# Moving the load of x and the store of a finished result to other places in SyncE's list of transfers

## The chip, the cores and the metric

The kernel runs on one core of one Trainium2 chip. The metric is the device time of one execution in microseconds (us), lower is better. The kernel before was timed three times: 526.02, 528.16 and 535.95 us, median 528.16 us. One further execution was recorded by the hardware profiler; its own time is 532.02 us and the span of its instructions is 530.2 us. All rows below are from that execution.

## What is computed

For each of 8 batches there is a matrix of 2048 x 2048 (`adj`, 16 MB in float32) and 2048 x 64 features (`x`, 0.5 MB):

```python
Ws = 0.5 * (W + jnp.swapaxes(W, -1, -2))
A = jax.nn.sigmoid(U @ U.T)
K = Ws * A[None, :, :]
deg = jnp.maximum(K.sum(axis=-1), EPS)
d = jax.lax.rsqrt(deg)
K = K * d[:, :, None] * d[:, None, :]
return w_scale * jnp.einsum('bnm,bmc->bnc', K, x)
...
x = _layernorm(x + _L0_gnn_ref(x, adj, L0_gnn_U, L0_gnn_w_scale), axis=-1)
```

`K` is symmetric, so only blocks on and above the diagonal are formed.

## The kernel before, in words

The 2048 x 2048 matrix is cut in a 4 x 4 grid of blocks of 512 x 512. A **unit** (I, J) with I <= J is one block and its mirror block (J, I). There are 10 units (`UNITS`), 4 of them on the diagonal, and 16 block loads of 1 MB each (`LOADS`), numbered m = 0 to 15; a unit off the diagonal takes two numbers, first the mirror block, then the block itself: units four to ten, (0,1), (2,3), (0,2), (1,3), (0,3), (1,2), (0,0), take loads 3-4, 5-6, 7-8, 9-10, 11-12, 13-14 and 15. Each block load is issued as two transfers of 512 KB (h = 0, 1), each with a semaphore of its own (L566). They go through a ring of four slots, `w_ring`, so load m waits until load m - 4 has been used: a mirror block until TensorE has transposed it (`mirrored`), the other block until VectorE has added it (`summed`).

A unit has four chunks of 128 rows; 40 chunks (c = 0 to 39) or 20 pairs (m0 to m19 in the written order of TensorE) make a batch. For each pair TensorE transposes the mirror block into PSUM (`mirror<-ident,w_ring`, L1061), VectorE adds the block (L675) and multiplies by A (L691) into `s_store`; ScalarE sums the rows (L876), GpSimd the columns (L644). In the step after, TensorE multiplies the stored chunks with the scaled x, once as they are (L1142) and once transposed (L1115, copied by ScalarE at L902, multiplied at L1156).

The loop `all_steps` runs over b = 0 to 9. **Step b** loads and forms batch b, multiplies batch p = b - 1, and finishes batch q = b - 2. TensorE's work of a step stands in a list written by hand (`ORDERS`), in which the transposes of batch b lie among the products of batch p. The work on a finished batch is spread through the step: `scale_y` (VectorE, L733) writes `res`, after chunk 5 of VectorE's list; GpSimd adds x to it (`residual`, L589, counted by `x_added`, after chunk 5), centres it, and multiplies by 1/std (`normalise`, L601, counted by `normed`, after chunk 16). There is one `res` buffer, so `scale_y` of the next batch waits for `out_stored`, the landing of the store. There are two `x_in` buffers: the load of x for batch b overwrites the one that batch b - 2 used and so waits for `x_added`. The first reader of the new x is `scale_x` (L719) in step b + 1, after chunk 5 is added.

SyncE (SP) issues the loads of adj and of x in program order, and what stands first and waits holds back all that is behind. In the kernel before SP issues x of batch b inside load m = 15, behind the wait for the slot. The store of a result (0.5 MB, rows of 256 bytes) is issued by ScalarE (ACT) in `store`, L916, after it has copied tile n = `STORE_AT` = 15, behind a wait for `normed`.

Of the kernel before, what the change touches and what calls it, by code (L numbers as in the profile page):

```python
# [35 lines left out]
B, N, C, R = 8, 2048, 64, 16  # L36
# [10 lines left out]


UNITS = [(2, 2), (1, 1), (3, 3), (0, 1), (2, 3), (0, 2), (1, 3), (0, 3), (1, 2), (0, 0)]
DOUBLED = 3  # L50

# [30 lines left out]
def places():  # L84

    a_at, s_at, at, end = {}, {}, 0, 0
    for u, I, J, k, _, width in CHUNKS:
        a_at[I, J, k] = at
        at += width
        for parity in range(2):  # L90
            if parity == 1 and u >= DOUBLED:
                s_at[1, I, J, k] = s_at[0, I, J, k]
            else:
                s_at[parity, I, J, k] = end
                end += width
    return a_at, s_at, at, end
# [160 lines left out]

MEAN_AT, VARIANCE_AT = 4, 7
RESIDUAL_AT, CENTRE_AT, NORMALISE_AT = 5, 9, 16
SQUARE_AT, ROOT_AT, STORE_AT = 8, 11, 15  # L260

END_TILED = [g for g, (_, tiles) in enumerate(END_GROUPS) if tiles]
END_PLACE = {g: i % 2 if i < 4 else (i - 4) % 3 for i, g in enumerate(END_TILED)}
# [14 lines left out]
    return before[-1] if before else None  # L278


X_LOAD_AT = LOAD_OF[0, 0]
ROWS_LAG = 8

END_PAIR = 0
# [31 lines left out]
def propagate(nc, x, adj, U, w_scale, out):  # L316
    with ExitStack() as ctx:
# [17 lines left out]
        res = sbuf("res", [P, NT, C])  # L335
# [198 lines left out]
        @block.sync  # L534
        def _(sp):
            sp.dma_start(u_in, U.rearrange("(t p) r -> p t r", p=P)).then_inc(u_landed, 16)

            def load_x(b, parity):
                sp.dma_start(x_in[parity][:, :, :], node_rows(x[bass.ds(b, 1), :, :]))\
                    .then_inc(x_landed[parity], 16)  # L540

            def step(b, parity):
                if not has(b, 0):
                    return
                for m, (row, col, u, _) in enumerate(LOADS):
                    before = (m - W_SLOTS) % NL
                    batch_before = b if m >= W_SLOTS else b - 1
                    _, _, unit_before, mirror_before = LOADS[before]
                    for h in range(2):

                        if has(batch_before, 0):
                            if mirror_before:
                                sp.wait_ge(mirrored, batch_before * NP + 2 * unit_before + 2)
                            else:
                                sp.wait_ge(summed, batch_before * NC + KB * unit_before + 2 * h + 2)
                        if m == X_LOAD_AT and h == 0 and has(b, 1):

                            if has(b, 2):
                                sp.wait_ge(x_added, b - 1)
                            load_x(b, parity)
                        first = row * SB + h * 2 * P
                        sp.dma_start(w_ring[:, m % W_SLOTS, 2 * h:2 * h + 2, :],  # L566
                                     node_rows(adj[bass.ds(b, 1), first:first + 2 * P, col * SB:(col + 1) * SB]))\
                            .then_inc(w_landed[m % W_SLOTS][h], 16)
                if not has(b, 1):
                    load_x(b, parity)  # L570

            all_steps(step)
            sp.wait_ge(end_normed, 2)
            first = KB * 3
            sp.dma_start(node_rows(out[bass.ds(B - 1, 1), first * P:(first + KB) * P, :]),
                         end_res[:, first:first + KB, :]).then_inc(end_stored, 16)
            sp.wait_ge(out_stored, 16 * (B - 1))
            sp.wait_ge(end_stored, 16 * 4)
# [72 lines left out]
        def _(dve):  # L651
# [25 lines left out]
            def times_a(b, parity, c):  # L677

                u, I, J, k, _, width = CHUNKS[c]
                dve.wait_ge(summed, b * NC + c + 1)  # L680
                if isinstance(b, int) and b == 0:
                    dve.wait_ge(a_ready, c + 1)
                if k == 0:


                    read = b - (1 if u >= DOUBLED else 2)
                    if due(count := read * NB + UNIT_DONE[I, J]):
                        dve.wait_ge(s_turned, count)
                        dve.wait_ge(naturals_used, read * NC + NATURAL_DONE[I, J])
                at, a0 = S_AT[parity, I, J, k], A_AT[I, J, k]  # L690
                dve.tensor_tensor(row_halves(s_store[:, at:at + width]), mirrored_chunk(parity, c),  # L691
                                  row_halves(a_store[:, a0:a0 + width]), ALU.mult).then_inc(s_ready, 1)
# [143 lines left out]
        def _(act):  # L836
# [126 lines left out]
            def step(b, parity):  # L963
                p, q = b - 1, b - 2
                if not has(b, 1) and has(b, 2):
                    copy_y(q, 1, NB)
                    end_squares_of(1)
                    end_root_of(1)
                    end_store(q, 1)
                    act.wait_ge(end_stored, 16 * 4)  # L970
                    return
                if not has(b, 0):
                    end_step(p, 1 - parity)
                    return
                if not has(b, 1):
                    logistics()
                if has(b, 2):
                    copy_y(q, 0, EVEN_DONE)
                    copy_y(q, 1, NB)
                if has(b, 1):  # L980
                    root_degrees(p)
                order, rows = tensor_order(order_name(b)), 0
                for i, (kind, item) in enumerate(order):
                    if kind == "t":
                        for n, placed in GROUPS[item][1]:
                            copy_back(p, 1 - parity, n, placed, GROUPS[item][1][-1][0])
                            if n == SQUARE_AT and has(b, 2):
                                squares_of(q)
                            if n == ROOT_AT and has(b, 2):
                                root_variance(q)  # L990
                            if n == STORE_AT and has(b, 2):
                                store(q)
                    if has(b, 1) and (kind == "t" or (kind, item) == ("s", 0)):
                        multiplied = [ring_before("pair", m) for what, m in order[:i] if what == "m"]
                        ready = max((n + 1 for what, n, earlier in multiplied if what == "pair" and not earlier), default=0)
                        for c in range(2 * rows, NC if kind == "s" else 2 * ready):
                            sum_row(b, parity, c)
                        rows = max(rows, ready)
                    if (kind, item) == ("s", 0):
                        copy_column_sums(b, parity)  # L1000
                if b == B - 1:
                    for c in range(2 * rows, NC):
                        sum_row(b, parity, c)
# [245 lines left out]
```

## Time and profile before

| What | Kernel before |
|---|---|
| time, median of three | 528.16 us (526.02 to 535.95) |
| the profiled execution: time, span | 532.02 us, 530.2 us |
| TensorE busy | 456.5 us, 86% |
| VectorE busy | 409.9 us, 77% |
| ScalarE, GpSimd busy | 345.5 us, 338.3 us |
| chain that ended last, by engine | PE 55%, DMA 24%, ACT 6%, DVE 6%, issue 5%, SP queue 4% |
| transfers | 143.71 MB, mean 271 GB/s |
| block loads | 256 transfers of 512 KB, median 7.4 us from issue to landing |
| loads of x | 8 of 512 KB, median 6.7 us |
| stores of a result by ACT | 7 of 512 KB, median 15.1 us |

Times in rows are us from the start of the span unless they are marked ns. PE is TensorE, DVE is VectorE, ACT is ScalarE, POOL is GpSimd, SP is SyncE; "SPq" and "ACTq" are transfers issued by those engines. Busy time says how much an engine worked, not whether the end of the kernel waited for it; for that one reads the idle time ahead of an instruction and what ended it. The line numbers are those of the kernel before.

### The profile page before, as it was taken

Reading aid. Unit: us, or ns where it says so; the run is one execution under the profiler, and the core shown is the slowest. Engines: PE = TensorE matmul, PEld = TensorE weight load, DVE = VectorE, ACT = ScalarE, POOL = GpSimd, SP = SyncE. Lnnn points to the kernel's source line nnn. Section 1 sums busy time; section 2 is a strip of 40 time slices with the busy share of each in tenths; the row PEclk is TensorE's granted clock in tenths of the full one; section 3 lists DMA queues with packets and bytes.
Section 4 is the critical chain, followed back from the end, with each engine's and each line's share of the span. In section 5 each row is a group of like instructions: output and inputs, shape, how many; then the busy total and the mean of one; then the engine's idle time right before and its main releaser. Section 6 shows DMA issues by size and latency. Waiting matters only on the chain.

```text
span 530.2 us, 14922 instructions
## 1 busy us (share of the span) xinstructions
PE 456.5 (86%) x5680; PEld 242.9 (46%) x5680; DVE 409.9 (77%) x772; ACT 345.5 (65%) x965; POOL 338.3 (64%) x323
## 2 busy tenths in 40 slices
PE   4777689999998799979998899979998899989992
PEld 3434345455454454445454454445444454445540
DVE  4697769778998399878997699869997599854533
ACT  3587748766777558757776757865876567866321
POOL 1288727874788457993878657884699457972110
PEclk9999999999999799999999999999999899989997
DMA  8899978989699968999699968998799968950020
GB/s 266 267 333 380 279 264 292 364 275 351 222 327 329 328 203 267 354 299 373 209 319 322 366 239 273 381 320 299 260 325 330 336 200 284 384 136 1 2 60 21
DMA packets 104983, 143.71 MB, mean 271 GB/s; under 512 B 39376, under 2 KB 39376, under 8 KB 104912
## 3 DMA queue, kind: packets, MB, share of 16 engines
q1 hardware_dynamic: 88736, 138.69, 76.8%
q10 hardware_dynamic: 16176, 4.06, 3.4%
q8 instruction: 45, 0.74, 0.6%
q14 instruction: 26, 0.21, 0.1%
HBM read 138.54 MB, written 4.19 MB: 269 GB/s over the span
## 4 chain that ended last, share of the span: by engine, by line
PE 55%; DMA 24%; ACT 6%; DVE 6%; issue 5%; SPq 4%; DVEq 0%; ACTq 0%
PE y L1142 25%; DMA w_ring<-in_adj_dram 24%; PE mirror L1061 10%; PE y L1156 8%; PE turned L1115 6%; SPq L566 4%; DVE mirror L675 2%; ACT summed_row L876 2%; ACT back L902 1%; PE turned L1074 1%; PE y L1029 1%; ACT y_t L908 1%; DVE x_scaled L719 1%; PE mirror L1134 1%; ACT a_store L883 1%
## 5 line engine op out<-in xcount | busy, mean ns | idle before, releaser
L644 POOL TENSOR_TENSOR colacc<-colacc,s_store 128x512 f32<-128x512 f32 (+2 forms) x232 | 265.3, 1144 | 58.5 <-DVE s_store L691 30.2
L675 DVE TENSOR_TENSOR mirror<-mirror,w_ring 128x512 f32<-128x512 f32 (+1 forms) x320 | 180.9, 611 | 61.0 <-PE mirror L1061 39.7
L1142 PE MATMUL y<-s_store,x_scaled 128*64 128x512 f32 (+3 forms) x640 | 203.9, 559 | 4.1 <-DVE x_scaled L719 4.0
L691 DVE TENSOR_TENSOR s_store<-mirror,a_store 128x512 f32<-128x512 f32 (+1 forms) x320 | 179.2, 602 | 21.6 <-PE y L1142 20.2
L902 ACT ACTIVATE back<-turned 128x512 f32<-128x512 f32 x210 | 116.9, 595 | 111.0 <-PE turned L1115 72.0
L876 ACT ACTIVATE summed_row<-s_store 128x512 uint8<-128x512 f32 (+1 forms) x320 | 176.9, 564 | 0.0
L1156 PE MATMUL y<-back,x_scaled 128*64 128x512 f32 (+3 forms) x504 | 162.3, 535 | 0.0
L1061 PEld LDWEIGHTS mirror<-ident,w_ring 64*128 64x128 f32 x2176 | 89.9, 150 | 144.9 <-issue 62.9
L1061 PE MATMUL mirror<-ident,w_ring 64*128 64x64 f32 x2176 | 114.4, 243 | 38.7 <-DMA w_ring<-in_adj_dram 34.2
L1115 PE MATMUL turned<-ident,s_store 64*128 64x64 f32 x1680 | 74.5, 228 | 12.4 <-ACT back L902 12.4
L1142 PEld LDWEIGHTS y<-s_store,x_scaled 128*64 128x64 f32 x640 | 54.8, 140 | 62.8 <-issue 49.0
L1115 PEld LDWEIGHTS turned<-ident,s_store 64*128 64x128 f32 x1680 | 63.5, 143 | 25.8 <-ACT back L902 20.7
L876 ACT ACTIVATION_READ_ACCUMULATOR summed_row<-s_store 128x1 f32 x320 | 63.8, 199 | 0.0
L636 POOL TENSOR_TENSOR colacc<-s_store 128x256 f32<-128x256 f32 x24 | 17.5, 729 | 51.3 <-DVE s_store L691 51.3
L1156 PEld LDWEIGHTS y<-back,x_scaled 128*64 128x64 f32 x504 | 42.5, 137 | 14.0 <-issue 11.5
L589 POOL TENSOR_TENSOR res<-res,x_in 128x1024 f32<-128x1024 f32 x7 | 16.6, 2367 | 9.5 <-DVE res L733 9.5
L1029 PE MATMUL y<-back 16*128 16x512 f32 (+1 forms) x40 | 20.7, 1092 | 1.5 <-ACT a_store L883 1.5
L1156 PE MATMUL y<-a_store,x_scaled 128*64 128x512 f32 (+3 forms) x72 | 21.1, 524 | 0.0
L883 ACT ACTIVATE a_store<-y 128x512 f32<-128x512 f32 (+1 forms) x20 | 10.4, 573 | 15.5 <-PE y L1029 9.8
L601 POOL TENSOR_TENSOR res<-res,rstd 128x1024 f32<-128x1024 f32 x7 | 13.4, 1911 | 10.1 <-ACT rstd L912 10.1
L1029 PE MATMUL turned<-back 16*128 16x512 f32 (+2 forms) x40 | 17.3, 922 | 0.0
L940 ACT ACTIVATE a_store<-mirror 128x512 f32<-128x512 f32 x16 | 8.6, 601 | 11.3 <-PE mirror L1134 11.3
(73 smaller groups left out, 212.3 us busy)
## 6 DMA issues: line engine op xcount, KB each, us to landing
w_ring<-in_adj_dram SPq DMA_DIRECT2D x256, 512.0 KB, 7.4
x_in<-in_x_dram SPq DMA_DIRECT2D x8, 512.0 KB, 6.7
out_dram<-res ACTq DMA_DIRECT2D x7, 512.0 KB, 15.1
out_dram<-w_ring ACTq DMA_DIRECT2D x3, 128.0 KB, 2.6
res<-in_L_gnn_U_dram SPq DMA_DIRECT2D x1, 128.0 KB, 4.1
out_dram<-w_ring SPq DMA_DIRECT2D x1, 128.0 KB, 2.3
w_col<-in_L_gnn_w_scale_dram ACTq DMA_DIRECT2D x1, 0.5 KB, 3.3
```

Source lines behind the costliest of these rows:

```text
L566: sp.dma_start(w_ring[:, m % W_SLOTS, 2 * h:2 * h + 2, :], node_rows(adj[bass.ds(b, 1), first:first + 2 * P, col * SB:(col + 1) * SB]))\
L636: pool.tensor_tensor(acc, chunk0[:, width0 - width:width0], chunk, ALU.add)\
L644: pool.tensor_tensor(acc, acc, chunk, ALU.add).then_inc(cols_added, 1)
L675: dve.tensor_tensor(chunk, chunk, row_halves(w_blocks(m, k, col0 // P, KB)), ALU.add).then_inc(summed, 1)
L691: dve.tensor_tensor(row_halves(s_store[:, at:at + width]), mirrored_chunk(parity, c), row_halves(a_store[:, a0:a0 + width]), ALU.mult).the ...
L876: act.activation(summed_row[:, SB * (c % 2):SB * (c % 2) + width], s_store[:, at:at + width], ACT.Copy, accum_out=row_sums[:, KB * I + k, ...
L902: act.activation(row_halves(back[:, back_slot(parity, n), 0:width]), half_blocks(turned[:, :, at:at + width // 2]), ACT.Copy).then_inc(bac ...
L1029: pe.matmul(logit_bank(c)[:, 0:width], u_t[r, row0:row0 + P], u_t[r, J * SB + col0:J * SB + SB], start=True, stop=True).then_inc(a_logits, 1)
L1061: last = pe.transpose(banks[:, h, at:at + H], w_ring[row_half(h), load % W_SLOTS, j, P * k:P * k + P], ident[row_half(h), row_half(h)])
L1115: last = pe.transpose(turned[:, h, to:to + H], s_store[row_half(h), at:at + P], ident[row_half(h), row_half(h)])
L1142: pe.matmul(y[lane(J), J % 2, P * block0:SB], x_scaled[:, KB * I + k, :], s_store[:, at:at + SB - P * block0], start=first[J] == ("natural ...
L1156: product = pe.matmul(y[lane(I), I % 2, 0:P * blocks], x_scaled[:, KB * J + k, :], tile[:, into:into + P * blocks], start=first[I] == ("ba ...
```

## The change

Three things are edited. The load of x of batch b is issued at the first load of the sixth unit (m = 7) instead of m = 15, and now ahead of the wait for that load's slot. The store of a result is taken from ScalarE and given to SyncE: SP issues the store of batch b - 3 in step b ahead of load m = 4 (the second load of the fourth unit), so a step later than ScalarE did; the store of batch 5 follows the last step. The batch that is finished last but one (6) is still stored by ScalarE in the end stage, and the last one as before. Third, the set of units whose chunks have two buffers is written as a set of names instead of a count; it holds the same three units, the first three of `UNITS`.

```diff
-DOUBLED = 3
+DOUBLED = {(1, 1), (2, 2), (3, 3)}
...
-X_LOAD_AT = LOAD_OF[0, 0]
+X_LOAD_AT, STORE_LOAD_AT = min(LOAD_OF[UNITS[5]], LOAD_OF[UNITS[5][::-1]]), LOAD_OF[UNITS[3]]
...
+            def store(q):
+                sp.wait_ge(normed, q + 1)
+                sp.dma_start(node_rows(out[bass.ds(q, 1), :, :]), res[:, :, :]).then_inc(out_stored, 16)
+
...
+                    if m == STORE_LOAD_AT and has(b, 3):
+                        store(b - 3)
+                    if m == X_LOAD_AT and has(b, 1):
+                        if has(b, 2):
+                            sp.wait_ge(x_added, b - 1)
+                        load_x(b, parity)
                     for h in range(2):
...
-                        if m == X_LOAD_AT and h == 0 and has(b, 1):
-                            if has(b, 2):
-                                sp.wait_ge(x_added, b - 1)
-                            load_x(b, parity)
...
             all_steps(step)
+            store(B - 3)
...
-                            if n == STORE_AT and has(b, 2):
-                                store(q)
```

The first place is SP's list in step 3, between load m = 1 and load m = 8. `w_ring<-in_adj_dram` are the block loads, two rows to a load; `x_in` is x, `out_dram<-res` the store. Before:

```order
L566 DMA w_ring<-in_adj_dram 128x2x512 [waits mirrored] x2
L566 DMA w_ring<-in_adj_dram 128x2x512 [waits summed] x10
L566 DMA w_ring<-in_adj_dram 128x2x512 [waits mirrored] x2
L566 DMA w_ring<-in_adj_dram 128x2x512 [waits summed] x2
L566 DMA w_ring<-in_adj_dram 128x2x512 [waits mirrored] x2
```

In the changed kernel the same place reads:

```order
L566 DMA w_ring<-in_adj_dram 128x2x512 [waits mirrored] x2
L566 DMA w_ring<-in_adj_dram 128x2x512 [waits summed] x4
L544 DMA out_dram<-res 128x16x64 [waits normed]
L566 DMA w_ring<-in_adj_dram 128x2x512 [waits summed] x6
L539 DMA x_in<-in_x_dram 128x16x64 [waits x_added]
L566 DMA w_ring<-in_adj_dram 128x2x512 [waits mirrored] x2
L566 DMA w_ring<-in_adj_dram 128x2x512 [waits summed] x2
L566 DMA w_ring<-in_adj_dram 128x2x512 [waits mirrored] x2
```

The ten transfers of loads 2 to 6 now have the store behind the fourth and x behind the tenth. The second place is the end of the batch in SP's list, loads 11 to 15, before:

```order
L566 DMA w_ring<-in_adj_dram 128x2x512 [waits mirrored] x2
L566 DMA w_ring<-in_adj_dram 128x2x512 [waits summed] x2
L566 DMA w_ring<-in_adj_dram 128x2x512 [waits mirrored] x2
L566 DMA w_ring<-in_adj_dram 128x2x512 [waits summed] x2
L539 DMA x_in<-in_x_dram 128x16x64 [waits x_added,mirrored]
L566 DMA w_ring<-in_adj_dram 128x2x512
L566 DMA w_ring<-in_adj_dram 128x2x512 [waits mirrored]
```

Here x went out between the wait for load 15's slot and load 15 itself; in the changed kernel load 15 follows load 14 directly. The third place is ScalarE's list where the store was, before:

```order
L902 ACTIVATE back<-turned 128x2x4x64 [waits back_used,s_turned] x2
L876 ACTIVATE summed_row,row_sums<-s_store 128x512 [waits s_ready,row_added_up] x2
L902 ACTIVATE back<-turned 128x2x4x64 [waits back_used,s_turned] x2
L916 DMA out_dram<-res 128x16x64 [waits normed]
L902 ACTIVATE back<-turned 128x2x4x64 [waits back_used,s_turned] x2
```

In the changed kernel the transfer and its wait are gone and the copies stand in a row:

```order
L903 ACTIVATE back<-turned 128x2x4x64 [waits back_used,s_turned] x2
L877 ACTIVATE summed_row,row_sums<-s_store 128x512 [waits s_ready,row_added_up] x2
L903 ACTIVATE back<-turned 128x2x4x64 [waits back_used,s_turned] x4
L877 ACTIVATE summed_row,row_sums<-s_store 128x512 [waits s_ready,row_added_up] x2
L903 ACTIVATE back<-turned 128x2x4x64 [waits back_used,s_turned] x2
```

What moved is only the issue of the two kinds of transfer; no instruction of TensorE, VectorE or GpSimd changes its place.

## Rows read from the trace of the kernel before

**Rows 1.** Chain that ended last, in order of time; start, us, what.
```profile
307.42 0.70 DVE x_scaled L719
```

**Rows 2.** Windows from one scaling of x to the next; stretch, length, busy, PEclk, DMA share, GB/s.
```profile
128.70:190.60 61.90, 54.44 (x698) 29.22 (x700) 49.46 (x94) 41.13 (x117) 42.91 (x40) 0.94 0.88 293
190.60:248.90 58.30, 52.28 (x700) 27.97 (x702) 49.53 (x94) 41.05 (x117) 42.96 (x40) 1.00 0.91 305
...
307.40:365.40 58.00, 52.28 (x700) 27.98 (x702) 49.46 (x94) 41.06 (x117) 42.96 (x40) 1.00 0.91 311
365.40:426.10 60.70, 53.77 (x700) 28.65 (x700) 49.60 (x94) 41.16 (x117) 42.94 (x40) 0.97 0.89 297
```

**Rows 3.** Waits of TensorE in these windows, from 128.7 on; us, times, longest.
```profile
PE mirror L1061 <- DMA w_ring<-in_adj_dram: 5.1, 4, 3.0
...
PE mirror L1061 <- DMA w_ring<-in_adj_dram: 3.7, 4, 1.2
...
PE mirror L1061 <- DMA w_ring<-in_adj_dram: 3.9, 4, 1.3
...
PE mirror L1061 <- DMA w_ring<-in_adj_dram: 3.4, 4, 1.4
...
PE mirror L1061 <- DMA w_ring<-in_adj_dram: 3.5, 2, 2.6
PE mirror L1061 <- DVE s_store L691: 1.1, 1, 1.1
...
PE mirror L1061 <- DMA w_ring<-in_adj_dram: 2.7, 4, 1.0
```

**Rows 4.** Timeline of TensorE, three of step 5's four waits for loads.
```profile
339.42 0.59 PE L1061 MATMUL mirror<-ident,w_ring 64*128 64x64 f32 x12 [0.41 <-DMA w_ring<-in_adj_dram]
345.37 0.59 PE L1061 MATMUL mirror<-ident,w_ring 64*128 64x64 f32 x12 [0.56 <-DMA w_ring<-in_adj_dram]
...
353.33 0.52 PE L1061 MATMUL mirror<-ident,w_ring 64*128 64x64 f32 x10 [1.40 <-DMA w_ring<-in_adj_dram]
```

**Rows 5.** Windows of step 5, columns as in Rows 2.
```profile
300.00:309.00 9.00, 7.92 (x124) 4.68 (x122) 8.18 (x23) 6.97 (x22) 2.99 (x6) 1.00 1.05 378
309.00:318.00 9.00, 9.00 (x108) 4.15 (x105) 8.70 (x19) 4.12 (x13) 7.03 (x8) 1.00 0.53 181
318.00:332.00 14.00, 12.72 (x190) 7.10 (x188) 13.18 (x22) 11.24 (x33) 10.86 (x9) 1.00 0.83 273
332.00:338.00 6.00, 6.00 (x82) 3.14 (x80) 5.39 (x10) 4.78 (x14) 5.43 (x5) 1.00 1.09 368
338.00:344.00 6.00, 5.59 (x80) 2.93 (x76) 4.76 (x9) 5.32 (x15) 5.42 (x5) 1.00 1.06 401
```

**Rows 6.** DMA queue, kind: packets, MB, share of 16 engines (q10 is ScalarE's).
```profile
q10 hardware_dynamic: 16176, 4.06, 3.4%
```

**Rows 7.** Line L916, the seven stores by ScalarE.
```profile
DMA to landing us min/median/max: 3.8/15.1/16.5
```

**Rows 8.** Line L566 at 343.5: load 15's first half, issued behind x.
```profile
L566 SPq DMA_DIRECT2D w_ring<-in_adj_dram x1: 4372/4372/4372, 343.5 to 343.5; - x1
```

**Rows 9.** Line L566 at 338.7: load 14's second half.
```profile
L566 SPq DMA_DIRECT2D w_ring<-in_adj_dram x1: 477/477/477, 338.7 to 338.7; - x1
...
DMA to landing us min/median/max: 9.4/9.4/9.4
```

**Rows 10.** Line L566 at 300.4: load 3's second half, ahead of the store's new place.
```profile
L566 SPq DMA_DIRECT2D w_ring<-in_adj_dram x1: 368/368/368, 300.4 to 300.4; - x1
...
DMA to landing us min/median/max: 7.3/7.3/7.3
```

**Rows 11.** Line L566 at 315.9: load 6's second half, ahead of x's new place.
```profile
L566 SPq DMA_DIRECT2D w_ring<-in_adj_dram x1: 368/368/368, 315.9 to 315.9; - x1
```

**Rows 12.** Timelines of VectorE and of GpSimd in step 5: scale_y and residual.
```profile
309.23 1.22 DVE L733 TENSOR_TENSOR res<-mirror,d_scale 128x1024 f32<-128x1024 f32 x1
...
310.52 2.37 POOL L589 TENSOR_TENSOR res<-res,x_in 128x1024 f32<-128x1024 f32 x1 [0.17 <-DVE res L733]
```

More of the change, by code:

```diff
@@ L90, in places @@
         for parity in range(2):
-            if parity == 1 and u >= DOUBLED:
+            if parity == 1 and (I, J) not in DOUBLED:
                 s_at[1, I, J, k] = s_at[0, I, J, k]
@@ L259 @@
 RESIDUAL_AT, CENTRE_AT, NORMALISE_AT = 5, 9, 16
-SQUARE_AT, ROOT_AT, STORE_AT = 8, 11, 15
+SQUARE_AT, ROOT_AT = 8, 11
 END_TILED = [g for g, (_, tiles) in enumerate(END_GROUPS) if tiles]
@@ L683, in times_a @@
                 if k == 0:
-                    read = b - (1 if u >= DOUBLED else 2)
+                    read = b - (2 if (I, J) in DOUBLED else 1)
                     if due(count := read * NB + UNIT_DONE[I, J]):
```

## The prediction

> **What bounds the kernel now.** I read the chain that ended last first, to find a mark that returns once a step: the scaling of x by VectorE, which stands in the chain at 307.42 [rows 1]. With windows cut from one such mark to the next I get the length of a step, TensorE's busy time in it, and its clock [rows 2]. Two steps with the granted clock at 1.00 last 58.3 and 58.0 us, with the same 52.28 us of TensorE work in each. VectorE works 49.5 us of them, ScalarE 41, GpSimd 43, the transfers hold a share of 0.91. So TensorE is the fullest engine, but it stands idle 58.3 - 52.3 = 6.0 us a step.
>
> The waits of TensorE in the same windows say what a large part of this idle time is [rows 3]: 3.4 to 3.9 us in an undisturbed step are waits of the transposes of a fresh block for its load. If I take these waits off the step, 58.3 - 3.7 = 54.6 and 58.0 - 3.4 = 54.6. The same number twice says that they add straight to the step: nothing else fills in when they are short. They do not lie all over the step. In step 5 the first is at 339.4 and the last at 353.3 [rows 4], in the pairs of the last three units.
>
> The windows of step 5 tell why they lie there [rows 5]. From 309 to 318 the 16 DMA engines are busy for a share of 0.53, and from 318 to 332 for 0.83; then it is 1.09 and 1.06 (packets overlap, so full is a little over 1). The store by ScalarE goes out at the start of the full stretch, and x in the middle of it, ahead of load 15, for which TensorE waits longest (1.40 us). From 300 to 309 the share is again 1.05: this is the queue that x's turn has left behind, loads 0 to 3 of the next batch.
>
> **The store leaves the full stretch.** ScalarE's queue moved 16,176 packets in 3.4% of the span [rows 6]: 18.0 us, and by 2,048 packets a store (2,048 rows of 256 bytes) that is 18.0 / 7.9 = 2.3 us of all 16 engines for each. In the full stretch this is 2.3 us by which every later block load lands late. TensorE's first two waits in step 5 are 0.41 and 0.56 us, 1.0 us together [rows 4]; 2.3 us is more than both, so they go. The last two, 3.4 - 1.0 = 2.4 us, wait for load 15, and here x comes in.
>
> **x leaves it too.** When x is issued, the transfer behind it is held at the issue: load 15's first half took 4.37 us to issue [rows 8], where its neighbours take 0.4 to 0.5 [rows 9, 11]. Without x load 15 is issued 4.4 us earlier, at 343.1 and 343.6. It is then bound by the queue. The half before it landed at 338.7 + 9.4 = 348.1 [rows 9]; less the store's 2.3, 345.8; then two halves of 512 KB at 401 GB/s [rows 5], 1.3 us each, so the second lands at 348.4. TensorE, with its four waits of 3.4 us gone, would want it at 353.33 - 3.4 = 349.9. Slack 1.5 us. All four waits of a step should therefore go.
>
> **What the new places cost.** *x at load 7.* SP reaches it behind load 6, issued at 315.9 [rows 11]. Its wait for GpSimd's residual is over at 310.52 + 2.37 = 312.9 [rows 12], so it costs nothing. Behind it in SP's list stand all later loads, 7 and 8 first. x's packets are as many as a store's: 2.3 us from below, 4.4 us from above if SP is held as long as at the old place. The idle share around the place is 9 x 0.47 = 4.2 us before 318 and 14 x 0.17 = 2.4 us after [rows 5]; I take the cost as hidden. If that cover is gone, loads 9 to 14 are late by up to 2.2 us, and TensorE's waits of pairs 14 to 18 come back.
>
> *The store at load 4.* SP reaches it behind load 3's second half, issued at 300.4; `normed` is a step old, so there is no wait. That half landed at 307.7 [rows 10]. The store's packets lie behind it and need 2.3 us: landing at 310.0. VectorE's `scale_y` writes the buffer and starts at 309.23 [rows 12]; it waits for that landing. That would be a stall of 0.8 us, with VectorE's chunks 6 and on, the residual on GpSimd and TensorE's pair 4 queued behind it. But the 7.3 us of load 3 hold the queue that x has left behind. Without x the same half should land in 4 to 5 us, and the store in 6.5 to 7.5, against 309.23 - 300.8 = 8.4 us that are there. Bounds on the landing from issue: 3.8 us (the last store, alone on the DMA engines) and 16.5 us [rows 7]. I take 7. Load 4 is held up to 4.4 us, issued by 305.2 and with 7.3 us to land there by 312.5. It is needed for chunk 12; VectorE has ended `scale_y` at 310.5 and then has six chunks at 49.5 / 40 = 1.2 us [rows 2], until about 317. It is hidden.
>
> *ScalarE* loses an issue and a wait; with 41 us of work in a step of 58 [rows 2] that is worth nothing. *The set of doubled units* names the same units: no address changes.
>
> **The sum.** TensorE's waits for loads from step 2 on [rows 3]: 5.1 + 3.7 + 3.9 + 3.4 + 3.5 + 2.7 = 22.3 us. The wait of 1.1 us put down to VectorE ended, like its neighbours, when load 15 landed; 23.4 us. Step 1, which has no store, I leave out. I give back 1.4 us for rests of waits and small stalls: gain 22.0 us. Against the profiled execution, 532.0 - 22.0 = 510.0 us. Two of its steps are longer for another reason: TensorE's own work took 54.44 and 53.77 us instead of 52.28, at granted clocks of 0.94 and 0.97 [rows 2], so at the lower level for a part of it, and both steps have the longest single waits, 3.0 and 2.6 us. If the waits go these falls should go too: 2.2 + 1.5 = 3.7 us, 506.3. The median of the three runs is 3.9 us under the profiled one, about these falls; 528.2 - 22.0 = 506.2. Both ways lead to **506 us**.
>
> **One rule against it.** The windows show that ScalarE's store took its share from the block loads, 1.09 at 332 to 338, so it already ran on the same engines [rows 5]. The Trainium skill (DMA: Bandwidth & Descriptors, Issuing engines are not separate DMA queues) says that transfers started by any engine interleave on the same 16 DMA engines, and that issuing from several saves only the sequencer's time. By that rule the change of queue gains nothing and costs SP the issue; what can gain is the change of time alone. The trace agrees with the first half. If nothing were gained by the store's part, about 1.0 us of each step's waits would stay, and the time would be 506 + 6 = 512.
>
> **The rivals.** *Half of it comes back (0.17).* SP is held the full 4.4 us at load 7, loads 7 and 8, else issued at 318 to 321, go out 2.2 us late, and the DMA engines have no time to make it up. For it: at 318 to 332 the share is already 0.83. Against: 4.2 us of idle just before. Price up to 2.2 us in each of six steps: 506 + 13 = 519; with half of it, 512.
>
> *No change to be measured (0.10).* The waits only move: TensorE is kept by the ring of four slots, not by the bandwidth. For it: the full share at 300 to 309 is due to slots coming free in a bunch. Against: the transfers of a step hold 0.91 x 58.3 = 53 us of share [rows 2]; at the full stretch's 1.07 that is 50 us, under 54.6. Result 522 to 530.
>
> *Slower: `scale_y` waits for the store (0.07).* If the store on SP's queue lands as ScalarE's did, 15.1 us after issue [rows 7], it is 300.8 + 15.1 = 315.9, a stall of 6.7 us in steps 3 to 7: 33 us, 506 + 33 = 539. It decides from a stall of 22 / 5 = 4.4 us on, a landing 12.8 us after issue. For it: half of the seven stores took 15.1 us or more. Against: those shared the engines with a separate full queue; here the store has only what was queued ahead of it. The Trainium skill (DMA: Bandwidth & Descriptors, Anatomy of one DMA) says completion can be surprisingly delayed when the target is HBM; the lone store's 3.8 us does not show much of it.
>
> **How the numbers follow.** The first case, waits gone, has 0.66 and its own range is 500 (all of 23.4 us, a clock that never falls, from the fastest run 526.0 less some more at the end) to 512. The range of 8 in 10 takes in the second case to its end: 500 to 518. A measurement of this kernel can tell about 2% from no change, here 517.6 us. Faster by over 2%: 0.66 + 0.13 of the second case = 0.79; within 2%: 0.04 + 0.10 = 0.14; slower: 0.07.
>
> **What would show it.** Steps from scaling to scaling of 54.5 to 55.5 us; TensorE's waits for loads after step 2 under 5 us in total; DMA share above 0.7 in the stretch that had 0.53; x landed before load 7 with SP held no more than 3 us; no gap ahead of `scale_y` from the store's landing; the store landed 6 to 8 us after issue. A gap ahead of `scale_y`, or waits of TensorE that now lie at pairs 10 to 14, would make the prediction wrong.

## The result, and the profile after

The changed kernel takes **508.67 us** (median of four runs, 507.56 to 510.44); the kernel before, in four runs beside it, 529.46 us. The ratio is 0.9631, with a 95% interval from 0.9565 to 0.9698. The profiled execution took 507.88 us against 532.02 before: 24.1 us less, where its own sum had forecast 532.0 - 506.3 = 25.7. Times are medians of all runs; the ratios and intervals leave out runs in a slower state with a lower granted clock, to which the profiled execution of the kernel before (532.02 us) belongs, so the part of the clock in the account below is that of this one execution.

The page of the changed kernel: the span, the busy time of the engines, the granted clock of TensorE in 40 slices, and the chain by engine and by line:

```profile
span 506.1 us, 14916 instructions
PE 450.1 (89%) x5680; PEld 240.4 (48%) x5680; DVE 409.3 (81%) x772; ACT 344.4 (68%) x965; POOL 338.0 (67%) x323
...
PEclk9999999999999999999999999999999999999997
...
PE 30%; DMA 15%; ACT 3%; DVE 2%; issue 2%; SPq 1%; ACTq 0%; DVEq 0%
PE y L1141 14%; DMA w_ring<-in_adj_dram 11%; PE y L1155 6%; PE mirror L1060 5%; DMA out_dram<-res 4%; PE turned L1114 4%; SPq L566 1%; PE mirror L1133 1%; ACT back L903 1%; ACT summed_row L877 1%; ACT y_t L909 1%; DVE x_scaled L720 0%; PE turned L1133 0%; DVE s_store L692 0%; DVE mirror L676 0%
```

TensorE's own work fell by 6.4 us, 456.5 to 450.1, with the same 5680 matmuls: before the last slice the clock no longer drops in any slice. The block loads held 24% of the chain before and hold 11% now. The chain after covers little more than half of the span, so I take its shares as a hint only.

Windows from one scaling of x to the next, steps 2 to 7, columns as in [rows 2]:

```profile
125.50:181.30 55.80, 52.13 (x702) 28.01 (x701) 49.52 (x95) 40.98 (x117) 42.93 (x40) 1.00 0.93 312
181.30:236.80 55.50, 52.36 (x700) 28.09 (x700) 49.27 (x95) 40.87 (x117) 42.89 (x40) 1.00 0.93 319
236.80:292.50 55.70, 52.26 (x700) 27.98 (x700) 49.36 (x94) 40.89 (x117) 42.91 (x40) 1.00 0.96 325
292.50:348.90 56.40, 52.26 (x700) 27.98 (x702) 49.33 (x94) 40.97 (x117) 42.95 (x40) 1.00 0.94 318
348.90:405.00 56.10, 52.27 (x700) 28.04 (x700) 49.50 (x94) 40.92 (x117) 42.89 (x40) 1.00 0.94 320
405.00:461.20 56.20, 52.41 (x718) 28.65 (x716) 46.47 (x86) 42.04 (x120) 41.11 (x36) 1.00 0.72 241
sum 335.70, PE 313.70 PEld 168.75 DVE 293.45 ACT 246.67 POOL 255.68; mean PE 52.28 PEld 28.12 DVE 48.91 ACT 41.11 POOL 42.61
```

And the same sum over the same six steps before, 128.7 to 484.8:

```profile
sum 356.10, PE 318.59 PEld 170.62 DVE 293.47 ACT 247.25 POOL 255.87; mean PE 53.10 PEld 28.44 DVE 48.91 ACT 41.21 POOL 42.64
```

TensorE's waits over these six steps in the changed kernel (us, times, longest); before they were 23.4 us [rows 3]:

```profile
PE mirror L1060 <- DMA w_ring<-in_adj_dram: 5.6, 10, 0.9
...
PE turned L1073 <- issue: 1.5, 2, 0.8
PE mirror L1060 <- DVE s_store L692: 0.6, 1, 0.6
```

This closes the account to 0.2 us. The six steps lost 356.1 - 335.7 = 20.4 us: 23.4 - 6.2 = 17.2 of waits for loads, 318.59 - 313.70 = 4.9 of TensorE's own work at the granted clock, less 1.5 of a wait that was not there before (L1073). (The 6.2 count the wait of 0.6 us put down to VectorE, as the 23.4 count one of 1.1.) Of the other 3.7 us of the span, 3.2 came ahead of step 2. And the step without the waits for loads and at L1073 is what the prediction took it to be: 55.8 - 0.6 - 0.8 = 54.4, then 54.8, 54.7, 54.6 and 54.6.

Two stretches of step 5, which now lies 15 us earlier; compare with those from 309 and from 318 in [rows 5]:

```profile
294.00:303.00 9.00, 9.00 (x106) 4.16 (x104) 8.73 (x19) 4.15 (x13) 7.03 (x8) 1.00 0.75 248
303.00:316.00 13.00, 11.72 (x170) 6.36 (x170) 12.68 (x21) 10.53 (x31) 9.94 (x8) 1.00 0.97 312
```

The slack stretch, share 0.53 before, is filled to 0.75, and the next one from 0.83 to 0.97. Two of SyncE's transfers shortly before them, the store and the load behind it (start, us at the issue), then the stores of the whole run (min/median/max in ns, and landing in us):

```profile
285.15 0.47 SPq L544 DMA_DIRECT2D out_dram<-res  x1
...
286.85 4.09 SPq L566 DMA_DIRECT2D w_ring<-in_adj_dram  x1
```

```profile
L544 SPq DMA_DIRECT2D out_dram<-res x6: 467/470/478, 173.8 to 442.4; - x6
...
DMA to landing us min/median/max: 6.7/7.3/7.9
```

The store itself is issued in 0.47 us; the block load behind it is held 4.09 us. The store lands at 285.15 + 7.6 = 292.8, and the chain of waits goes straight through it:

```profile
285.15 7.61 DMA out_dram<-res
292.75 0.04 DVEq L732
292.79 0.42 DVE x_scaled L720
```

That looks like VectorE waiting for the store, but its timeline shows no idle time ahead of `scale_y`:

```profile
293.25 1.15 DVE L692 TENSOR_TENSOR s_store<-mirror,a_store 128x512 f32<-128x512 f32 x2
294.32 1.22 DVE L734 TENSOR_TENSOR res<-mirror,d_scale 128x1024 f32<-128x1024 f32 x1
```

Only its sequencer stood at the wait, while the engine still worked on what had been issued. `scale_y` came 1.6 us after the landing; in the other steps 1.0 to 2.0 us.

### The profile page after: what moved, and what is told of

It reads as the page before. It is cut to its first block, busy times and chain, and to the rows that moved or that the text cites. A ratio compares the mean times of both kernels' runs of the same rounds, so it can differ in the third digit from the quotient of the medians.

```text
span 506.1 us, 14916 instructions
## 1 busy us (share of the span) xinstructions
PE 450.1 (89%) x5680; PEld 240.4 (48%) x5680; DVE 409.3 (81%) x772; ACT 344.4 (68%) x965; POOL 338.0 (67%) x323
## 4 chain that ended last, share of the span: by engine, by line
PE 30%; DMA 15%; ACT 3%; DVE 2%; issue 2%; SPq 1%; ACTq 0%; DVEq 0%
PE y L1141 14%; DMA w_ring<-in_adj_dram 11%; PE y L1155 6%; PE mirror L1060 5%; DMA out_dram<-res 4%; PE turned L1114 4%; SPq L566 1%; PE mirror L1133 1%; ACT back L903 1%; ACT summed_row L877 1%; ACT y_t L909 1%; DVE x_scaled L720 0%; PE turned L1133 0%; DVE s_store L692 0%; DVE mirror L676 0%
## 5 line engine op out<-in xcount | busy, mean ns | idle before, releaser
L1141 PE MATMUL y<-s_store,x_scaled 128*64 128x512 f32 (+3 forms) x640 | 200.1, 545 | 4.1 <-DVE x_scaled L720 4.0
L692 DVE TENSOR_TENSOR s_store<-mirror,a_store 128x512 f32<-128x512 f32 (+1 forms) x320 | 179.2, 602 | 14.4 <-PE y L1141 13.0
L1114 PE MATMUL turned<-ident,s_store 64*128 64x64 f32 x1680 | 73.3, 226 | 12.4 <-ACT back L903 12.4
L1114 PEld LDWEIGHTS turned<-ident,s_store 64*128 64x128 f32 x1680 | 62.2, 140 | 25.9 <-ACT back L903 20.7
L1028 PE MATMUL y<-back 16*128 16x512 f32 (+1 forms) x40 | 20.7, 1093 | 1.5 <-ACT a_store L884 1.5
```

Source lines behind the costliest of these rows:

```text
L1028: pe.matmul(logit_bank(c)[:, 0:width], u_t[r, row0:row0 + P], u_t[r, J * SB + col0:J * SB + SB], start=True, stop=True).then_inc(a_logits, 1)
L1114: last = pe.transpose(turned[:, h, to:to + H], s_store[row_half(h), at:at + P], ident[row_half(h), row_half(h)])
L1141: pe.matmul(y[lane(J), J % 2, P * block0:SB], x_scaled[:, KB * I + k, :], s_store[:, at:at + SB - P * block0], start=first[J] == ("natural ...
```

## Experiments

Diffs stand against the kernel before for the first, else against the changed kernel. Each ratio is to the kernel before, with its 95% interval. The kernels ran in three sets ("calls" in the expectations), each on one chip beside the same runs of the kernel before: 530.1, 528.01 and 529.26 us. The first four experiments are the first set. TensorE's waits for GpSimd appear in rows as "turned ... <- issue"; why is told below. "Six steps" are steps 2 to 7 of the profiled execution, from scaling of x to scaling of x.

**x alone.** x goes to its new place; ScalarE stores as before.

```diff
-X_LOAD_AT = LOAD_OF[0, 0]
+X_LOAD_AT = min(LOAD_OF[UNITS[5]], LOAD_OF[UNITS[5][::-1]])
...
+                    if m == X_LOAD_AT and has(b, 1):
+                        if has(b, 2):
+                            sp.wait_ge(x_added, b - 1)
+                        load_x(b, parity)
                     for h in range(2):
```

> The kernel before with the load of x moved to load 7; the store stays with ScalarE at its old time. My theory (both moves take work out of a full stretch of the DMA engines, and each is worth its own waits): the waits for load 15 go, the two ahead of it, about 1.0 us a step, stay at least in part. Time 511 to 517 us. Rival (x alone carries the gain): as the changed kernel, 507 to 510. Rival (the store alone carries it): 524 or more.

512.25 us, ratio 0.9687 [0.9615, 0.9759]. The waits for loads in five steps (130.4 to 410), and one at the transposes of load 11, behind the store of ScalarE:

```profile
PE mirror L1055 <- DMA w_ring<-in_adj_dram: 7.4, 14, 1.4
...
218.95 0.59 PE L1055 MATMUL mirror<-ident,w_ring 64*128 64x64 f32 x12 [0.40 <-DMA w_ring<-in_adj_dram]
```

So x is most of the gain, 530.1 - 512.25 = 17.9 us. Of the 16 waits for loads left in six steps, 8.2 us, fifteen lie at loads 11 to 15, which come after ScalarE's store. But the six steps are as short as in the changed kernel, where they take 335.70 us:

```profile
sum 335.91, PE 313.00 PEld 168.01 DVE 293.75 ACT 247.28 POOL 255.67; mean PE 52.17 PEld 28.00 DVE 48.96 ACT 41.21 POOL 42.61
```

The span is 4.2 us longer than the changed kernel's, and 3.7 of that lies in the first full step (60.6 us after 56.9), in which neither kernel has a store.

**The store alone.** The store at its new place, x back inside load 15.

```diff
-X_LOAD_AT, STORE_LOAD_AT = min(LOAD_OF[UNITS[5]], LOAD_OF[UNITS[5][::-1]]), LOAD_OF[UNITS[3]]
+X_LOAD_AT, STORE_LOAD_AT = LOAD_OF[0, 0], LOAD_OF[UNITS[3]]
```

> The changed kernel with the load of x back inside load 15. My theory: the first two waits of a step go, load 15 lands 2.3 us earlier and TensorE comes 1.0 us earlier for it, so about 1.1 us of 2.4 stays; and because the queue that x leaves behind is back at 300 to 309, the store lands about when scale_y wants it, a stall of 0 to 1 us in five steps. Time 513 to 520 us. Rival (store alone carries the gain): 507 to 510. Rival (x alone carries it): 524 or more.

530.78 us; the four runs are 522.28, 530.08, 531.47 and 533.2, so no gain is to be seen, and one of some us isn't ruled out. Two of five steps, and the waits for loads in all five:

```profile
127.20:186.10 58.90, 53.65 (x702) 28.57 (x700) 49.49 (x94) 41.00 (x117) 42.98 (x40) 0.97 0.89 293
...
244.80:305.00 60.20, 54.85 (x702) 29.50 (x700) 49.50 (x95) 41.03 (x117) 42.97 (x40) 0.94 0.92 307
```

```profile
PE mirror L1060 <- DMA w_ring<-in_adj_dram: 14.7, 13, 2.0
```

The waits fell, as expected: 14.7 us (15.9 with one of 1.2 put down to VectorE) against 20.7 in five steps before. But those that are left gather at load 15, behind x, in single waits of up to 2.0 us. And the clock was at 0.94 to 0.97 in all five steps, for a part of each at the lower level of 1.2 GHz, so that TensorE's work took 53.6 to 54.9 us instead of 52.3: 8.3 us more over the five, against 3.6 in the same steps before. In this execution 4.8 us fewer waits stand against 4.7 us more for the clock; the five steps took 297.3 us after 297.4. The expectation missed this. That the edit brings the falls of the clock isn't shown, though the granted clock of its four runs, 0.964 to 0.978, is mostly below the 0.973 to 0.984 of the thirteen of the kernel before.

**The store on SyncE at its old time.** x at its new place; SyncE issues the store of batch b - 2 ahead of load 11, about when ScalarE did.

```diff
-                    if m == STORE_LOAD_AT and has(b, 3):
-                        store(b - 3)
+                    if m == STORE_LOAD_AT and has(b, 2):   # STORE_LOAD_AT = 11
+                        store(b - 2)
```

> The changed kernel with the store of batch b - 2 issued by SyncE ahead of load 11 of the same step: about the time at which ScalarE issued it before, but on SyncE's queue. If only the time counts (the store takes 2.3 us of the DMA engines wherever it is issued), this is as x moved alone, within 3 us of e1. If the queue counts, SyncE is held 3 to 4 us at load 11 in the full stretch, each of loads 11 to 15 lands late by that, and it is 6 x 1.5 = 9 us or more slower than e1.

532.54 us (525.26 to 538.05), ratio 1.001 [0.9951, 1.0068]: 20 us over the first experiment by the medians and 17 by the ratios. It differs from it in the queue of one transfer; the first store is issued 22.3 us into its step here and 22.2 there. SyncE's list at that place, and TensorE behind it:

```profile
268.72 0.38 SPq L544 DMA_DIRECT2D out_dram<-res  x1
...
271.32 4.64 SPq L566 DMA_DIRECT2D w_ring<-in_adj_dram  x1
```

```profile
280.75 0.34 PE L1059 MATMUL mirror<-ident,w_ring 64*128 64x64 f32 x4 [2.04 <-DMA w_ring<-in_adj_dram]
```

Load 10's second half landed at 276.2, load 11's first at 280.6: 4.4 us between them, where a half takes 1.3 at full rate, so load 11 is some 3 us late, in the stretch where TensorE waits for the loads. The store itself landed 9.2 us after its issue, sooner than the 15.6 (median) of the first experiment. The six steps take 358.3 us, 22.4 more than there: 13.9 of waits for loads and 8.6 of TensorE's own work, since the clock fell in four of them.

**The store on ScalarE at the new time.**

```diff
-                    if m == STORE_LOAD_AT and has(b, 3):
-                        store(b - 3)
...
+                    if (kind, item) == ("s", 0) and has(b, 2):   # ScalarE's list
+                        store(q)
```

> The changed kernel with the store issued by ScalarE at the end of the same step (ahead of its last row sums), about the time at which SyncE issues it in the changed kernel, but on ScalarE's own queue. If only the time counts: within 2 us of the changed kernel's 508.7. If the queue counts the other way (the store shares the engines with the block loads and lands 13 to 16 us after issue, as ScalarE's did before), scale_y waits for it 4 to 7 us in five steps: 528 to 543 us.

511.42 us, ratio 0.965 [0.9562, 0.9738]. The stores (median to landing) and `scale_y` in one of three steps in which it now waits:

```profile
out_dram<-res ACTq DMA_DIRECT2D x7, 512.0 KB, 10.5
```

```profile
353.90 1.23 DVE L731 TENSOR_TENSOR res<-mirror,d_scale 128x1024 f32<-128x1024 f32 x1 [1.03 <-issue]
```

A store on ScalarE's queue lands 9.8 to 12.6 us after issue in the steps, some of them past `scale_y`; VectorE stands idle there for 3.3 us in all. The six steps take 339.2 us, 3.5 more than in the changed kernel, 1.3 of that in a fall of the clock. In total time the queue is worth 2 to 3 us at the new place, which the intervals don't tell from nothing. The rest of the gain lies in when the two transfers go out.

**The changed kernel again, and its store one load later.** These two are of the second set. The repeat:

> The changed kernel once more, as the base for the three below on the same chip. 507 to 511 us. Its first measurement was 508.7, and x moved alone 512.2, of which about 3.6 us lay in step 1, where the two do not differ; a second base says how much of that is of the execution.

509.42 us, ratio 0.9693 [0.9609, 0.9777]. And the store ahead of load 5 instead of 4:

```diff
-X_LOAD_AT, STORE_LOAD_AT = ..., LOAD_OF[UNITS[3]]
+X_LOAD_AT, STORE_LOAD_AT = ..., min(LOAD_OF[UNITS[4]], LOAD_OF[UNITS[4][::-1]])
```

> The changed kernel with SyncE's store one block load later, ahead of load 5. In the changed kernel the store landed 1.6 us before scale_y began. One block load later means about 3 us later at SyncE, landing about 1 to 2 us after the time at which scale_y would begin: a stall of 1 to 2 us in each of five steps. My theory (scale_y is the deadline, with 1.6 us to spare): 513 to 519 us, with idle time ahead of scale_y in the profile. Rival (the result store has no deadline that matters, since VectorE makes up for it): 508 to 510.

518.98 us, ratio 0.9871 [0.9797, 0.9945]; 9.6 us over its neighbour. `scale_y` stands idle in five steps (us, times, longest), and in one of them TensorE behind it:

```profile
DVE res L734 <- issue: 11.4, 5, 2.7
```

```profile
243.93 1.23 DVE L734 TENSOR_TENSOR res<-mirror,d_scale 128x1024 f32<-128x1024 f32 x1 [2.38 <-issue]
...
245.21 0.65 PE L1060 MATMUL mirror<-ident,w_ring 64*128 64x64 f32 x14 [1.84 <-DVE res L734]
```

The deadline of the slower rival is real: with 11.4 us of stall the kernel is 9.6 us slower. The changed kernel passes it with 1 to 2 us to spare.

**Neither transfer.** x is loaded for the first batches only; six stores are left out, and so is VectorE's wait for them. It is of the second set.

```diff
-                    if m == X_LOAD_AT and has(b, 1):
+                    if m == X_LOAD_AT and b == 1:
...
-            store(B - 3)
```

> The changed kernel without the loads of x from batch 2 on (x of the batches 0 and 1 is used again) and without the stores of batches 0 to 5, and without the wait for them: what is left out is that data, so its time is the floor for any place of these transfers. My theory: an undisturbed step is 54.6 us and the changed kernel's waits for loads from step 2 on are 6.2 us, so 502 to 505. Rival (block loads alone keep TensorE waiting, the two kinds of transfer cost nothing any more): 507 to 509.

508.32 us (505.93 to 513.63), ratio 0.9658 [0.9561, 0.9755], after 509.42 us and 0.9693 of the changed kernel in this set, where 502 to 505 was expected. Its six steps take 333.3 us, the repeat's 334.2, and five of the six agree to 0.1 us. So at their new places the two transfers cost at most about 1 us in the six steps, and something else sets the step. One step, its neighbours' waits (181.6 to 348.3), and the place at the end of the batch:

```profile
181.60:237.10 55.50, 52.15 (x700) 28.04 (x702) 49.43 (x95) 40.99 (x117) 42.92 (x40) 1.00 0.87 304
```

```profile
PE mirror L1053 <- DMA w_ring<-in_adj_dram: 1.7, 3, 0.8
...
PE turned L1066 <- issue: 1.5, 3, 0.7
```

```profile
286.43 1.32 POOL L640 TENSOR_TENSOR colacc<-colacc,s_store 128x256 f32<-128x256 f32 x2
...
287.85 1.07 PE L1066 MATMUL turned<-colacc,ones 128*32 128x512 f32 x8 [0.47 <-issue]
```

L1066 (L1073 in the changed kernel, L1074 before) is the first matmul on GpSimd's column sums of the batch. It starts 287.85 - (286.43 + 1.32) = 0.10 us after GpSimd's last addition. The same two rows of the kernel before are 1.0 us apart, and without idle time; those of the changed kernel 0.1 us:

```profile
300.09 1.34 POOL L644 TENSOR_TENSOR colacc<-colacc,s_store 128x256 f32<-128x256 f32 x2
...
302.44 1.06 PE L1074 MATMUL turned<-colacc,ones 128*32 128x512 f32 x8
```

```profile
286.12 1.33 POOL L645 TENSOR_TENSOR colacc<-colacc,s_store 128x256 f32<-128x256 f32 x2
...
287.55 1.06 PE L1073 MATMUL turned<-colacc,ones 128*32 128x512 f32 x8 [0.70 <-issue]
```

GpSimd had 1.0 us of slack at this place; with most of the waits for loads gone it is the last to arrive. That is a reading, so it was tried:

**GpSimd with less to do.** `normalise` works on the first 64 of 1,024 elements of each partition.

```diff
-pool.tensor_tensor(res[:, :, :], res[:, :, :], by_row(rstd), ALU.mult)
+pool.tensor_tensor(res[:, 0:1, :], res[:, 0:1, :], by_row(rstd)[:, 0:1, :], ALU.mult)
```

> The changed kernel with GpSimd's normalise cut to the first 64 of 1,024 elements of each partition (batches 0 to 6 are not normalised beyond them); order, waits and semaphores are the same. In the changed kernel GpSimd's last column sum ends 0.1 us before TensorE's column sums (L1073) in several steps, where it was 1.0 us before, and TensorE has idle times of 0.4 to 0.9 us there. New theory: the steps stop at 55.5 to 55.7 us, and not at 54.6, because GpSimd's column sums have become the last to arrive; with about 1.8 us less of work for it a step these idle times go, and it is 503 to 507 us, 1.5 to 5 us under the changed kernel in this call. Rival (the steps stop there because of the loads): the same time as the changed kernel.

This and all below are of the third set, but for the one with x one load earlier. 509.6 us, ratio 0.9649 [0.9595, 0.9703]; the changed kernel in the same set:

> The changed kernel as the base of this call, with nothing edited: 507 to 511 us.

509.79 us, ratio 0.9659 [0.9609, 0.9709]. In total time the two don't differ, and the expectation missed. In the steps they do:

```profile
69.90:130.40 60.50, 54.80 (x700) 28.70 (x702) 44.53 (x89) 39.90 (x116) 36.90 (x37) 0.97 0.88 300
130.40:185.40 55.00, 52.20 (x700) 27.94 (x700) 49.30 (x95) 40.92 (x117) 41.28 (x40) 1.00 0.91 311
```

```profile
93.19 0.59 PE L1060 MATMUL mirror<-ident,w_ring 64*128 64x64 f32 x12 [3.52 <-DMA w_ring<-in_adj_dram]
```

GpSimd does 1.6 us less a step; no idle time is left at L1073, and the steps from the second on are 55.0 to 55.7 us. The six steps take 331.8 us against 335.1 in the changed kernel of the same set; 1.3 of the 3.3 us are the waits at L1073, and 1.2 are shorter waits for loads. But its first full step took 60.5 us instead of 58.6: a wait of 3.52 us for load 7, behind x, and right after it a fall of the clock. So GpSimd's part, up to 0.5 us a step, is seen in the steps of one execution and not in the total.

**x alone, again.** The first experiment beside the changed kernel once more.

> x moved alone, again. Theory: with GpSimd as the bound of a step after x has moved, the store's move is worth 0 to 0.5 us a step, so this is within 3 us of the changed kernel in the same call. Rival (the store's move is worth what I took, 1.0 us a step): 6 us more than the changed kernel.

512.7 us, ratio 0.9693 [0.9637, 0.9748]: 2.9 us over the changed kernel of its set. The first time the distance was 512.25 - 508.67 = 3.6 us, over different sets. The intervals overlap, and the steps show less: six steps take 336.2 us here and 335.1 in the changed kernel of the set, and 335.9 and 335.7 the first time. TensorE's waits for loads are shorter by about 2 us with the store moved, 6.2 and 5.7 us after 8.2 and 7.9, but its waits for GpSimd are longer, 1.5 and 1.3 us after 0.1 and 0.4. So the part of the store is 0 to 3 us, and 0.2 and 1.1 in the steps in which there is one.

**x one load earlier.** x ahead of load 6, in the second set.

```diff
-X_LOAD_AT, STORE_LOAD_AT = min(LOAD_OF[UNITS[5]], LOAD_OF[UNITS[5][::-1]]), LOAD_OF[UNITS[3]]
+X_LOAD_AT, STORE_LOAD_AT = LOAD_OF[UNITS[4]], LOAD_OF[UNITS[3]]
```

> The changed kernel with x ahead of load 6's place in the list instead of load 7's. The residual ends at about the time SyncE gets there, so it waits little, and the DMA engines have nothing but one block load in flight then. If x at load 7 delays loads 7 and 8 (waits of pair 10 of 0.2 to 0.8 us in three steps, and VectorE's waits for loads): 506 to 508. If the holding of load 6 costs as much: 508 to 511.

507.16 us, ratio 0.9657 [0.9557, 0.9756], against 509.42 in its set; the intervals overlap, and the two profiled executions are alike, 506.85 and 506.84 us. The waits at the transposes of load 7 are gone. The first full step is 1.2 us shorter, the six behind it are 1.3 us longer.

**x one load earlier, and the squares one copy later.** `SQUARE_AT` 9 instead of 8 lets ScalarE copy for TensorE before it squares.

```diff
-SQUARE_AT, ROOT_AT = 8, 11
+SQUARE_AT, ROOT_AT = 9, 11
```

> x ahead of load 6, and ScalarE's squares one copy later (SQUARE_AT 9 in place of 8), so that TensorE doesn't wait 1.3 us for the second copy of a group. If GpSimd is the last to arrive in the step, TensorE's time won there isn't kept: 505 to 509 us, as x at load 6 was (507.2). If TensorE's own chain still sets the step: 500 to 503.

**505.46 us**, ratio 0.9576 [0.9527, 0.9624], the fastest of all, 4.3 us under the changed kernel of its set; each of its six runs is below each of the other's. TensorE's waits over five steps (127 to 405):

```profile
PE turned L1114 <- ACT back L903: 5.0, 10, 0.7
...
PE turned L1073 <- issue: 3.0, 4, 1.2
```

TensorE's waits for ScalarE's copies fell from 9.8 to 5.0 us in five steps, but 1.7 of that came back as waits for GpSimd (3.0 us after 1.3) and 2.1 as waits for loads (6.7 after 4.6), and the steps stayed at 55.4 to 56.0 us. That the steps keep this length whichever of TensorE's other waits is taken away fits GpSimd as their bound. The profiled execution is 1.9 us shorter than the changed kernel's, half of it ahead of the second step; where the rest of the 4.3 lies isn't shown.

## Why the forecast held, and where its steps were off

The forecast was 506 us, the measurement 508.67. Part of this nearness is luck: the sum was over six steps and gave them 25.7 us, of which 20.4 came, and 3.7 us came from the stretches that it left out. By its own steps:

- **The base of a step, 54.6 us.** It held: all steps less their waits give 54.4 to 54.8. What was off is the term of 1.4 us given back for rests of waits. It measured 6.2 us of waits for loads and 1.5 us for GpSimd, so two of the signs it named for itself missed: waits for loads under 5 us, and steps of 54.5 to 55.5 us, which came to 55.5 to 56.4. The prediction subtracted the waits from the step and took it that nothing else fills in, since two steps gave the same number. Both had waits over 3 us; they say nothing of what comes when the waits are gone. GpSimd's 1.0 us of slack stood in the trace of before, and it was not looked at. With it the step comes to about 55.5, which the run without both transfers shows; with less work for GpSimd it fell to 55.0 to 55.7.
- **x leaves the full stretch: all of its waits go.** Right, and by far the largest part: x alone gave 17.9 us, more than the 2.4 us a step, 14.4 in six, that the sum gave it. In its six steps 15.2 us of waits for loads went, and 5.6 us of TensorE's own work, that is of clock falls.
- **The clock falls go with the waits.** Right in the profiled execution: 3.7 us in the sum, 4.9 measured in the six steps. All windows stand at 1.00. What brings a fall about isn't shown.
- **The store is worth its first two waits, 1.0 us a step, 6 in all.** Too large: 0 to 3 us beside x, and 0.2 and 1.1 in six steps of two pairs of executions. Alone it brought no gain that could be measured. The waits that it was to remove are there with x moved alone, 8.2 us in six steps. The move takes about 2 us of them away, but 1 to 1.5 us of waits for GpSimd come in their place. The sum added the two moves as if each kept its worth beside the other.
- **x at load 7 costs nothing.** Nearly. The load behind it was held 2.1 to 3.7 us, where 3 had been named as the sign. It left waits of 0.2 to 0.8 us at the transposes of load 7 in three of seven steps, and in other executions with x at this place waits of 2.7 to 3.5 us in the first full step, four times. One load earlier they were gone, for at most about 2 us.
- **The store at load 4 lands about 7 us after issue, ahead of `scale_y`.** Right: 6.7 to 7.9 us, 1.0 to 2.0 us ahead. The load behind it was held 3.2 to 4.1 us, hidden as said.
- **ScalarE's lost issue is worth nothing.** No run tells against it; its busy time is 344.4 us after 345.5.
- **The rule against the change.** The Trainium skill (DMA: Bandwidth & Descriptors, Issuing engines are not separate DMA queues) has transfers of all issuers interleave on the same engines, and issuing from several saves only a sequencer's time. At the new time that is nearly so, 2 to 3 us. In the full stretch it is not: there the choice of queue alone made 512.25 or 532.54 us, and the measurement decides. What the trace shows for it is the load that is held behind 2,048 rows of 256 bytes on its own queue, 4.64 us, and lands late.
- **The rivals.** "Half of it comes back" named the right place, load 7, and a price of up to 2.2 us a step that was paid only in part. "No change" falls, with the share now 0.93 to 0.96 in steps 2 to 6. "Slower by `scale_y`" did not happen, but its mechanism is real and one load away.

What stays open: why the wait for load 7 in the first full step differs so between executions of like kernels (0.2, 0.6 and 2.9 us in the three of the changed kernel), and why some waits are followed by a fall of the clock and others of the same length are not.

## What to carry to other kernels

Look for transfers of many short rows in the stretch where the DMA engines are full, and move them to one where they are not. Don't put one there on the queue that feeds the bound engine: here that cost 17 to 20 us. A step less its waits is the least that the new step can be, not what it will be: before you promise it, measure the slack of the next engine at the place where it hands over. Two moves that relieve the same stretch need not add up: try each alone.

## What the runs showed of the hardware

- **A transfer of 2,048 rows of 256 bytes holds the next transfer on its queue.** It is itself issued in 0.47 us; the block load behind a store or a load of x took 1.2 to 5.0 us to issue in the steps instead of a median of 0.47, at every place tried (7.0 to 8.4 us behind the very first load of x).
- **How soon a store lands depends on the queue and on what fills it.** 3.9 us alone; 6.7 to 7.9 on SyncE's queue at the new place; 9.8 to 12.6 on ScalarE's queue at about the same time; in the full stretch 8.0 to 10.2 on SyncE's queue, and a median of 15.1 on ScalarE's [rows 7]. Twice, then, the store landed sooner on the queue of the loads; what it costs there is the load behind it.
- **A fall of the granted clock costs TensorE's work 1.3 to 2.8 us.** Over steps 2 to 6 of the executions, a window with one short fall to the lower level, 1.2 GHz, stands at 0.97 with 53.5 to 53.9 us of work, one with a fall twice as long at 0.94 with 54.4 to 55.0, all others at 1.00 with 51.9 to 52.5. Two falls in the kernel before, columns as in [rows 2]:

```profile
174.70:181.50 6.80, 5.13 (x52) 3.33 (x53) 1.16 (x2) 2.47 (x7) 2.53 (x2) 0.50 1.02 369
413.60:417.00 3.40, 3.40 (x26) 1.75 (x26) 0.62 (x2) 2.54 (x7) 0.77 (x1) 0.50 1.06 402
```

In the first full step with GpSimd lighter a wait of 3.5 us for a load came right before it; a wait of 2.9 us at the same place in the changed kernel was followed by none. Where a fall follows a late transfer, the transfer costs more than its wait.
